# Two heads in one 32-row column tile of the weighted values, with one copy and four turns a batch

**Profile.** The page is one execution under the profiler, slowest core; times in us unless marked ns, Lnnn a source line. Parts: engine busy times, 40 slices in busy tenths (PEclk is TensorE's granted clock), DMA queues, the critical chain, the costliest instruction groups (busy, mean ns, idle before and its releaser), DMA issues.

```text
span 406.1 us, 13724 instructions; the slowest of 8 cores (399.6 to 406.1 us)
## 1 busy us (share of the span) xinstructions
PE 339.2 (84%) x4943; PEld 220.7 (54%) x4943; DVE 334.0 (82%) x1123; ACT 284.4 (70%) x793; POOL 206.5 (51%) x593
## 2 busy tenths in 40 slices
PE   8599999999999999999999999999989730035664
PEld 3354565566666666666656666666677410035564
DVE  5168789999999999999999999997465589998593
ACT  3234899999999999999999999989832531014220
POOL 0111243666678758777676857877663210652200
PEclk9699999999999999999999999999986885555856
DMA  2965595497545433763555445820000200000000
GB/s 58 189 119 114 88 114 119 94 210 145 108 95 117 108 81 82 107 127 85 82 101 111 71 93 82 70 66 6 2 2 0 104 0 1 0 4 5 2 16 16
DMA packets 90042, 30.39 MB, mean 75 GB/s; under 512 B 75768, under 2 KB 89080, under 8 KB 89848
## 3 DMA queue, kind: packets, MB, share of 16 engines
q1 hardware_dynamic: 89832, 29.45, 39.0%
q10 hardware_dynamic: 144, 0.07, 0.1%
HBM read 11.94 MB, written 0.26 MB: 30 GB/s over the span
## 4 chain that ended last, share of the span: by engine, by line
PE 68%; issue 11%; DVE 10%; POOL 4%; ACT 3%; DMA 2%; SPq 1%; POOLq 0%; DVEq 0%; ACTq 0%
PE psum L1205 16%; PE psum L1155 15%; PE psum L1166 7%; PE psum L1236 6%; PE psum L1211 4%; PE psum L1269 3%; PE psum L1230 3%; PE psum L1080 3%; DMA bias_t<-in_L_attn_b_proj 2%; PE psum L1325 2%; PE psum L1251 2%; DVE top L916 1%; PE psum L1278 1%; DVE topi L925 1%; PE psum L1247 1%
## 5 line engine op out<-in xcount | busy, mean ns | idle before, releaser
L798 DVE TENSOR_REDUCE nmax<-psum 128x4 f32<-128x512 f32 x256 | 171.8, 676 | 15.0 <-PE psum L1205 13.6
L604 ACT ACTIVATE p<-psum 128x512 f32<-128x512 f32 x256 | 145.7, 603 | 1.9 <-PE psum L1211 0.8
L1211 PE MATMUL psum<-q,k 32*128 32x128 bf16 x1024 | 90.2, 216 | 0.0
L1205 PE MATMUL psum<-k,q 32*128 32x128 bf16 x1024 | 84.9, 215 | 3.6 <-ACT p L604 1.2
L1205 PEld LDWEIGHTS psum<-k,q 32*128 32x128 bf16 x1024 | 52.7, 92 | 51.8 <-issue 28.8
L1155 PE MATMUL psum<-p,vp 128*32 128x256 f32 x1024 | 68.5, 385 | 0.0
L1211 PEld LDWEIGHTS psum<-q,k 32*128 32x128 bf16 x1024 | 56.0, 92 | 3.0 <-ACT p L604 1.8
L477 POOL TENSOR_TENSOR qk_parts<-qk_rest,qk_parts 128x128 bf16<-128x128 f32 x32 | 14.6, 456 | 73.6 <-ACT qk_parts L552 73.6
L552 ACT ACTIVATE qk_parts<-psum 128x384 bf16<-128x384 f32 x64 | 28.0, 490 | 22.7 <-PE psum L1236 22.5
L552 ACT ACTIVATE pv_s<-psum 128x512 f32<-128x512 f32 x64 | 38.2, 597 | 5.0 <-PE psum L1155 4.0
L1166 PE MATMUL psum<-ident_p,pv_s 128*128 128x128 f32 x256 | 40.3, 280 | 0.1
(11 more groups left out here) (180 smaller groups left out, 740.7 us busy)
## 6 DMA issues: line engine op xcount, KB each, us to landing
xT_all<-in_xT SPq DMA_DIRECT2D x8, 256.0 KB, 3.3
x_all<-in_x SPq DMA_DIRECT2D x8, 256.0 KB, 3.3
cT_all<-in_ctxT SPq DMA_DIRECT2D x8, 240.0 KB, 3.0
c_all<-in_ctx SPq DMA_DIRECT2D x8, 240.0 KB, 3.4
iota_t<-const_iota SPq DMA_DIRECT2D x1, 1024.0 KB, 4.8
gel<-in_L_ffn_key_in SPq DMA_DIRECT2D x4, 128.0 KB, 9.1
k<-qk_parts SPq DMA_TRANSPOSE x32, 3.3
q<-qk_parts SPq DMA_TRANSPOSE x32, 3.3
```

The source lines that it names most:

```text
L604: nc.scalar.activation(p32[:, k, :], st_bank[k % 2][:, :], ACT.Exp, scale=SCALE).then_inc(s1["exp_ok"], 1)
L798: nc.vector.tensor_reduce(nmax[b % 2][:, MC * k:MC * k + MC], s_bank[k % 2][:, :].rearrange("q (g k) -> q g k", g=MC), AX.X, ALU.max, nega ...
L1205: last_s = mm(s_bank[at % 2][:, cols], q4[scored % DEEP][rows, slot, :], k4[scored % DEEP][rows, slot, :], start=True, stop=True)
L1211: last_st = mm(st_bank[k % 2][:, cols], k4[b % DEEP][rows, slot, :], q4[b % DEEP][rows, slot, :], start=True, stop=True)
```

**Timings so far.**

| what | value |
|---|---|
| time, median of 3 | 405.58 us (405.0 to 407.38) |
| profiled execution, span of its slowest core | 406.1 us (cores 399.6 to 406.1) |
| TensorE (PE) busy | 339.2 us, 84% |
| VectorE (DVE) busy | 334.0 us, 82% |
| ScalarE (ACT) busy | 284.4 us, 70% |
| GpSimd (POOL) busy | 206.5 us, 51% |
| copies of the weighted values, ACT | 64, 38.2 us, 597 ns each |
| turns of the weighted values, PE | 256, 40.3 us, 280 ns each |
| weighing, PE | 1024, 68.5 us, 385 ns each |
| stretch 100 to 250 us: busy of 150 us | PE 146.4, DVE 139.8, ACT 144.4 |

**Reference program.**

```python
q, k, v = jnp.split(x @ w_qkv.T, 3, axis=-1)          # 16 heads, E = 8 values a head, two maps a head
def sdpa(qi, ki):
    s = jnp.einsum('bnhd,bmhd->bhnm', qi, ki) * scale
    p = jax.nn.softmax(s, axis=-1)
    return jnp.einsum('bhnm,bmhe->bhne', p, v)
o = sdpa(q[:, :, :, 0], k[:, :, :, 0]) - lam * sdpa(q[:, :, :, 1], k[:, :, :, 1])
o = _rms_norm(o, sub_norm_w, EPS) * (1.0 - LAMBDA_INIT)
x = _layernorm(x + o.reshape(B, N, C) @ w_proj.T + b_proj)
x = _layernorm(x + cross_attention(x, ctx))
x = _layernorm(x + ffn(x))                            # its first norm takes statistics over all batches
```

**Modification.** A column tile of 32 rows now holds two heads: the odd group of a pair is added into the same bank columns, with its values 16 rows lower, by a view of `vp` that starts 16 columns earlier and so begins with the zeros of the head before. The four groups of a batch then fill one bank of 512 columns. It is copied once, in slot 5, and turned by four transposes, in slot 7. The permuted identity is laid out to match, so that VectorE reads as many sums and values as before.

```diff
-        pv_s = ring("pv_s", 2, [128, MC, T])
-        rs = sb1("rs", [T, 2 * MC, CG])
-        oa = ring("oa", 2, [T, 2 * MC, CG, E])
+        pv_s = sb1("pv_s", [128, MC, T])
+        rs = sb1("rs", [T, MC, PG])
+        oa = ring("oa", 2, [T, MC, PG, E])
...
-            def weighted_values(b, n):
-
-                act.wait_ge(s1["pv_ps"], upto(b, 4, 2 * n + 2))
-                copy(pv_s[n][:, :, :], pv_bank[:, :].rearrange("p (n t) -> p n t", t=T)).then_inc(s1["pvs_ok"], 1)
+            def weighted_values(b):
+
+                act.wait_ge(s1["pv_ps"], upto(b, 4, 4))
+                copy(pv_s[:, :, :], pv_bank[:, :].rearrange("p (n t) -> p n t", t=T)).then_inc(s1["pvs_ok"], 1)
...
-                    if c == 1 and live(i - 5):
-                        weighted_values(i - 5, 0)
...
+                values, u = vp[b % 6][:, :, :].rearrange("t h e -> t (h e)"), n % SHARE
                 for g in range(CG):
                     h = 2 * CG * (n // 2) + 2 * g + n % 2
-                    last = mm(pv_bank[VW * g:VW * g + VW, 2 * T * (n % 2):2 * T * (n % 2) + 2 * T], vp[b % 6][:, h, :],
-                              p32[:, 2 * n:2 * n + 2, T * g:T * g + T], start=True, stop=True, tile_position=(0, VW * g))
+                    at = VW * h - VW // SHARE * u
+                    last = mm(pv_bank[VW * g:VW * g + VW, 2 * T * (n // 2):2 * T * (n // 2) + 2 * T], values[:, at:at + VW],
+                              p32[:, 2 * n:2 * n + 2, T * g:T * g + T], start=(u == 0), stop=(u == SHARE - 1),
+                              tile_position=(0, VW * g))
...
                 for m in range(MC):
-                    last = nc.tensor.transpose(turned_at(MC * n + m), pv_s[n][:, m, :], ident_p[:, :])
+                    last = nc.tensor.transpose(turned_at(m), pv_s[:, m, :], ident_p[:, :])
...
-                    if c == 2 and live(i - 5):
-                        turn_back(i, i - 5, 0)
                     if c == 7 and live(i - 5):
-                        turn_back(i, i - 5, 1)
+                        turn_back(i - 5)
```

More of the change, by code:

```diff
@@ L27, in decoder_layer_kernel @@
     CG = 128 // VW
+    SHARE = 2
+    PG = CG * SHARE
     OWN = out.shape[0]
@@ L121, in decoder_layer_kernel @@
         p32 = sb1("p32", [T, SLOTS, MC * T])
-        pv_s = ring("pv_s", 2, [128, MC, T])
-        rs = sb1("rs", [T, 2 * MC, CG])
-        oa = ring("oa", 2, [T, 2 * MC, CG, E])
-        od = ring("od", 2, [T, 2, 2, CG * E])
+        pv_s = sb1("pv_s", [128, MC, T])
+        rs = sb1("rs", [T, MC, PG])
+        oa = ring("oa", 2, [T, MC, PG, E])
+        od = ring("od", 2, [T, 2, PG * E])
         osq = sb1("osq", [T, H, E + 1])
@@ L304, in od_heads @@
         def od_heads(b):
-            return od[b % 2][:, :, :, :].rearrange("p a b (g e) -> p (a b g) e", e=E)
+            return od[b % 2][:, :, :].rearrange("p a (g e) -> p (a g) e", e=E)
         block = ctx.enter_context(nc.Block())
         qkv_ps, p2T_ps, x2T_ps = bank[0][:, 0:384], bank[0][0:S, 0:128], bank[0][:, 128:256]
-        oh_ps = bank[1][:, 0:2 * MC * CG * OW]
-        turned_at = lambda m: bank[1][:, CG * OW * m:CG * OW * m + 128]
+        oh_ps = bank[1][:, 0:MC * PG * OW]
+        turned_at = lambda m: bank[1][:, PG * OW * m:PG * OW * m + 128]
         nmT_ps, proj_ps, s2_ps = bank[2][0:2 * MAPS, 0:128], bank[2][:, 128:256], bank[2][:, 256:256 + S]
@@ L556, in _ @@
             copy(ident_h[:, :], ident[:, :]).then_inc(wt_done, 1)
-            columns = ident[:, :].rearrange("p (g e) -> p g e", e=VW)
-            copy(ident_p[:, 0:CG * OW].rearrange("p (g e) -> p g e", e=OW), columns[:, :, 0:OW])
-            copy(ident_p[:, CG * OW:128].rearrange("p (g e) -> p g e", e=VW - OW), columns[:, :, OW:VW]).then_inc(perm_ok, 1)
+            rows = VW // SHARE
+            columns = ident[:, :].rearrange("p (g u e) -> p u g e", u=SHARE, e=rows)
+            copy(ident_p[:, 0:PG * OW].rearrange("p (u g e) -> p u g e", u=SHARE, e=OW), columns[:, :, :, 0:OW])
+            copy(ident_p[:, PG * OW:128].rearrange("p (u g e) -> p u g e", u=SHARE, e=rows - OW),
+                 columns[:, :, :, OW:rows]).then_inc(perm_ok, 1)
             def lambda_exp():
@@ L642, in _ @@
                     if c == 5 and live(i - 5):
-                        weighted_values(i - 5, 1)
+                        weighted_values(i - 5)
                     if c == 6 and live(b):
@@ L779, in head_sums @@
             def head_sums(b):
-                dve.wait_ge(s1["oh_ps"], upto(b, 2, 2))
+                dve.wait_ge(s1["oh_ps"], upto(b))
                 nc.vector.reciprocal(rs[:, :, :], oh[:, :, :, E]).then_inc(s1["rs_ok"], 1)
@@ L786, in head_values @@
                 nc.vector.tensor_tensor(oa[b % 2][:, :, :, :], oh[:, :, :, 0:E],
-                                        rs[:, :, :].unsqueeze(3).to_broadcast([T, 2 * MC, CG, E]), ALU.mult).then_inc(s1["oa_ok"], 1)
-            oh = oh_ps.rearrange("q (n g e) -> q n g e", n=2 * MC, e=OW)
+                                        rs[:, :, :].unsqueeze(3).to_broadcast([T, MC, PG, E]), ALU.mult).then_inc(s1["oa_ok"], 1)
+            oh = oh_ps.rearrange("q (n g e) -> q n g e", n=MC, e=OW)
             for i in range(STEPS):
@@ L852, in _ @@
                         a = oa[b % 2][:, :, :, :].rearrange("p (b s) g e -> p s b (g e)", s=2)
-                        nc.vector.scalar_tensor_tensor(od[b % 2][:, :, :, :].rearrange("p a b f -> p (a b) f"), a[:, 1], neg_lam[:, :],
+                        nc.vector.scalar_tensor_tensor(od[b % 2][:, :, :], a[:, 1], neg_lam[:, :],
                                                        a[:, 0], ALU.mult, ALU.add).then_inc(s1["od_ok"], 1)
@@ L1152, in weigh, with turn_back @@
                     pe.wait_ge(s2["kint_ok"], 2)
+                values, u = vp[b % 6][:, :, :].rearrange("t h e -> t (h e)"), n % SHARE
                 for g in range(CG):
                     h = 2 * CG * (n // 2) + 2 * g + n % 2
-                    last = mm(pv_bank[VW * g:VW * g + VW, 2 * T * (n % 2):2 * T * (n % 2) + 2 * T], vp[b % 6][:, h, :],
-                              p32[:, 2 * n:2 * n + 2, T * g:T * g + T], start=True, stop=True, tile_position=(0, VW * g))
+                    at = VW * h - VW // SHARE * u
+                    last = mm(pv_bank[VW * g:VW * g + VW, 2 * T * (n // 2):2 * T * (n // 2) + 2 * T], values[:, at:at + VW],
+                              p32[:, 2 * n:2 * n + 2, T * g:T * g + T], start=(u == 0), stop=(u == SHARE - 1),
+                              tile_position=(0, VW * g))
                 last.then_inc(s1["pv_ps"], 1)
-            def turn_back(i, b, n):
-                pe.wait_ge(s1["pvs_ok"], upto(b, 2, n + 1))
+            def turn_back(b):
+                pe.wait_ge(s1["pvs_ok"], upto(b))
                 wait(pe, s1["oa_ok"], b)
@@ L1227, in _ @@
                         else:
-                            pe.wait_ge(s1["pvs_ok"], 2 * B)
+                            pe.wait_ge(s1["pvs_ok"], B)
                         wait(pe, s1["y2_ok"], b)
```

**Effect.** Faster: a run takes 0.54% less time than it did.

The changed kernel took 403.91 us (median of 20 runs, 401.4 to 409.51) against 406.19 us for the kernel before (median of 20 runs on the same chips, 404.49 to 414.99). The ratio is 0.9946, 95% interval 0.9927 to 0.9965, so the change is worth 2.2 us (0.0054 x 406.2). The ratio leaves out the runs in which one die ran at a lower clock than the other.

The account below looks back on a forecast made before the run. The prediction took a closed cycle of ScalarE and TensorE stretches, 4.2 + 3.9 us with 0.15 us between, as the bound. Steady steps, drain and first steps summed to 405.6 - 1.0 - 2.2 - 0.5 = 401.9 us, range 395.5 to 405.5.

Parts of the forecast that it names:

- The steady step: Long steady stretch, batch step about 8.3 us: each step gains 0.05 us over some 21 steps, 1 us.
- dropped ScalarE copy: One 0.60 us copy of pv_s a batch, at 179.68, before ScalarE's 0.27 us wait for the projection.
- dropped turns: Four turns at 181.50, 0.44 us of TensorE's chain after the projection: TensorE reaches the x1T wait 0.44 us earlier and stands.
- The drain: While the pipeline drains, four steps of 7.05 us gain up to 0.6 us each from the dropped copy, 2.2 us.
- The forecast mechanism: In the drain, ScalarE's 0.30 us wait is for the second weighing, which hangs on exponentials the first copy delays.
- The first steps: After the fill, before the projection is waited for: some steps may gain half the drain's gain each, another 0.5 us.
- The second head's weighing: Adding into columns just written may be slower by 10%, costing 0.1 to 0.2 us a step, ending at 408 us.
- the loose case of 0.3 us a step: If the cycle is looser than read, each step drops 0.3 us and the time is near 396 us.

**Why the prediction was right on the side and the time, and wrong in its steps.**

The forecast was 401.9 us against 405.6, a gain of 3.7 us, with the range 395.5 to 405.5. Measured was a ratio of 0.9946 (0.9927 to 0.9965), 403.91 us against 406.19, a gain of 2.2 us. That the time fell near the forecast is in part luck: of the three terms one was too large and two too small, and a loss that was not foreseen came on top.

**The steady step: mechanism half right, size off.** The forecast was 1 us from the steady steps. It was said that the dropped ScalarE copy lies before a place where ScalarE waits anyway. That held: with a stand-in for the copy alone put back the steady step stays at 8.14 us and the kernel takes 404.14 us. It was also said that the dropped turns only let TensorE arrive earlier at a wait for ScalarE, and that a step gains 0.05 us. That step failed. The turns stood ahead of the second weighing, this weighing ended 0.07 us before ScalarE's remaining copy began, and the copy waited about 0.15 us for it. **The shorter step comes from the four turns:** with stand-ins for the turns alone put back, and the copy still gone, the mean step returns from 8.14 to 8.27 us and the kernel to 405.56 us, ratio 0.9988 (0.9967 to 1.001). Nor does TensorE stand at the wait for x1T now: it waits 0.17 us at the scores of slot 4, for an exponential of ScalarE that ends at 183.88 us. By the chain of waits this is why 0.44 us of turns gave only 0.14 us. The wait was not in any list, since two neighbouring ScalarE instructions normally overlap by 0.10 to 0.15 us and the wait only took this overlap away. The segment of ScalarE from the copy of the projection to the copy of x1T, which reads as busy without a gap, was 4.19 us long and could shrink to 4.03. Over the 16 steps of batches 10 to 26 the gain is 2.0 us; the term had 1 us for 21 steps.

**The drain: too large.** Four steps of 7.05 us that lose up to 0.6 us each, 2.2 us, were forecast; the drain, batches 26 to 31, gave 0.5 us. Only part of it has such steps: between the second copies of successive batches the trace of before has 7.14, 7.05 and 6.32 us, which became 6.98, 6.84 and 6.10. ScalarE does get through earlier, but then it waits 0.36 to 0.39 us for the scores of TensorE. The forecast mechanism, exponentials delayed by the first copy, is shown for 0.2 us: so much the copy alone put back costs over these batches, up to 0.14 us in one step. The turns alone put back cost less than 0.1 us there. The rest of the 0.5 us returns with neither alone, and its cause is open.

**The first steps: too small.** 0.5 us was forecast; without the disturbance below the stretch from the first row maximum to batch 10 gains 1.7 us (113.2 to 111.6). It was put down to the copy, and that step failed too. The same turns are the reason: with them alone put back, the first four steps take 7.31, 7.49, 7.62 and 7.84 us, those of before, and with the copy alone put back they stay at the 7.20, 7.47, 7.43 and 7.75 us of the changed kernel. It is the same up to batch 0 (33.5 us before, 33.8 with the turns back, 32.9 with the copy back and in the changed kernel) and from batch 5 to 10 (41.2, 41.2, 40.4, and 40.4 in the changed kernel with the load moved).

**What was not seen: the load that took part of the gain back.** In step 9 a 512 KB load of `w_q` and a 240 KB chunk go onto the DMA queue just ahead of the row maxima, whose 16 KB the scores of slot 3 wait for. In the profiled execution of the changed kernel the step that meets this took 9.55 us on the mean of the cores and up to 10.51, in the kernel before 8.63 and up to 9.76. With the load moved behind the last transposes of queries and keys it takes 8.25 and 8.32 us, the changed kernel took 402.34 us and the kernel before 405.74, and the change is worth 1.0% and not 0.5%. The one trace overstates the loss: there three cores fell to half clock behind the long step. On the mean of the cores over the timed runs, moving the load gave the changed kernel 1.0 us (398.7 to 397.7) and the kernel before 0.3 us (401.5 to 401.1). The Trainium skill, DMA: Bandwidth & Descriptors, section Queues, rings and completion order, states that each DMA engine consumes its descriptors in ring order; the trace agrees, as the row maxima issued at 83.25 us, behind the two loads, had TensorE waiting until 89.09.

Why the changed kernel is hit harder is only partly settled. Without the turns its slot 3 comes sooner after the issue of the row maxima: 4.3 us (186.08 to 190.36) against 4.7 us (185.42 to 190.14) before. With the turns put back the long step had a mean of 8.62 us, as in the kernel before, and with only the copy put back, the turns still gone, it had 8.93 us, which speaks for that. But these are eight cores of one execution each, 8.93 and 9.55 us are the same steps without the turns, and with the load in step 30 it was the kernel before that lost more (11.25 us for a step, ratio 1.0103), so the cost also depends on how the load meets the other transfers.

**What was right besides.** The second head's weighing, added into the columns just written, is not slower: 16 matmuls hold TensorE 1.00 us in the chain of waits in both kernels. And the loose case of 0.3 us a step did not come: the steps settle at 8.14 us, and in the chain of waits of the changed kernel from 178 to 200 us only TensorE and ScalarE appear.

The main cause, then, is the four turns fewer ahead of the second weighing: 0.14 us off an ordinary steady step, 2.0 us over batches 10 to 26, and 1.7 us ahead of them where no load disturbs. On the mean of the cores over the timed runs the change is worth 2.8 us (401.5 to 398.7); with the turns alone put back 2.5 of them are gone (401.2), with the copy alone put back 0.2 (398.9). The gain would be 3.4 us by the same measure, 0.6 more, without a load that meets the row maxima in one step. By the steps of the traces alone it is 4.1 us; the part behind batch 31, which was longer in the changed kernel's traces by up to 1.1 us, takes some of this back for a reason that is open.

**What to carry to other kernels.**

Where an engine seems busy without a gap, compare the start of each instruction with the end of the one before: where neighbours overlap as a rule and one pair does not, the second waits, and its releaser is on the cycle. When a step is made shorter, the transfers between steps lose the same time as slack; look for the one step that also carries a bulk load on that queue, since the mean over the steps hides it. And compare cores step by step: here the mean steady step agreed to about 0.01 us between cores and executions, while whole times moved by several us. One trace is not the kernel, though: three cores at half clock made the load look twice as dear as the mean of the cores over the timed runs does (1.9 against 1.0 us).

**What the runs showed of the hardware that was not expected.**

A wait of 1.9 us of TensorE was followed by half clock. On core 7 TensorE was busy 1.10 of the 3 us from 87 to 90 us and the granted clock was 0.50 from 90 to 99 us; the next step took 11.03 us, 2.9 us more than a steady step. So the transfer that was late by about 2 us cost this core about 5 us (2.3 in the step of batch 4 to 5, against 8.25 us undisturbed, and 2.9). On core 4 of the kernel before, TensorE was busy 2.62 of the 4 us from 88 to 92 (1.65 + 0.97), the clock stayed at 1.00, and the next step was the usual 8.06 us. The Trainium skill, TensorE: Matmul & The Clock Gate, Part 1, section What's actually happening, states that the default state is throttled and that activity releases the throttle; core 7 agrees, with 0.50 after the stretch of little work, 0.69 from 99 to 101 us and 1.00 from 101 to 103 us.

Moving a 512 KB load out of the way of one transfer into a step without a chunk load made the kernel before 1.0% slower. Its cost at a place could not be told from what else was issued in that step; of the three places tried, only the one behind the last transposes was free of it.
